# Attention with the probabilities as weights, 77-key heads in chunks of 128 positions, and expert registers loaded once per pair

**Profiler page.** How to read it: one execution, slowest core, us unless ns; L and a number is a source line. 1 busy time by engine, 2 the same in 40 slices (tenths; PEclk the granted TensorE clock), 3 DMA queues, 4 the chain that set the end, 5 groups by cost and what they waited for, 6 DMA issues and landing times.

```text
span 3921.0 us, 86854 instructions
## 1 busy us (share of the span) xinstructions
PE 3267.6 (83%) x30064; PEld 2328.5 (59%) x30064; DVE 2610.0 (67%) x5408; ACT 2162.6 (55%) x4381; POOL 1247.3 (32%) x1615
## 2 busy tenths in 40 slices
PE   7898888877878878998877877999887886777887
PEld 4566555566655546765655555667555665665565
DVE  8787877634468667566767756566876874525775
ACT  3556455566645546677544545667544654553554
POOL 3133324301243343123234334221334433304542
PEclk9999999888889989999989989999988998986899
DMA  6023100143200023311000013321000003440000
GB/s 261 2 85 122 72 3 16 54 120 100 66 13 3 19 63 104 93 48 45 12 21 15 1 51 104 84 61 56 18 21 20 5 24 91 118 120 25 18 2 12
DMA packets 211914, 212.93 MB, mean 54 GB/s; under 512 B 51808, under 2 KB 155168, under 8 KB 211232
## 3 DMA queue, kind: packets, MB, share of 16 engines
q1 hardware_dynamic: 203296, 190.58, 16.2%
q0 software_dynamic: 8192, 16.79, 1.4%
HBM read 135.98 MB, written 71.30 MB: 53 GB/s over the span
## 4 chain that ended last, share of the span: by engine, by line
PE 49%; DVE 18%; ACT 9%; issue 8%; SPq 8%; another core or an unknown queue 3%; DMA 3%; POOL 2%; ACTq 0%; DVEq 0%; POOLq 0%
PE ps L2082 12%; PE ps L2094 7%; PE ps L2072 6%; DVE mx L2464 4%; PE ps L2102 3%; PE ps L2164 3%; ACT pt L2308 3%; DVE pr L2470 3%; PE ps L2067 2%; PE ps L2041 2%; DMA block_rows<-sent 2%; PE ps L2114 2%; DVE kx L2613 1%; ACT xh L2264 1%
## 5 line engine op out<-in xcount | busy, mean ns | idle before, releaser
L2308 ACT ACTIVATE pt<-ps 77x512 f32<-77x512 f32 (+1 forms) x1408 | 770.8, 591 | 308.5 <-PE ps L2082 276.9
L2464 DVE TENSOR_REDUCE mx<-ps 128x8 f32<-128x616 f32 (+1 forms) x704 | 671.5, 954 | 367.8 <-PE ps L2072 328.3
L2317 ACT ACTIVATE og<-ps 128x256 f32<-128x256 f32 x704 | 268.9, 384 | 679.3 <-PE ps L2094 573.9
L2721 POOL TENSOR_TENSOR kx<-kT,in_tiles 128x308 f32<-128x308 f32 (+1 forms) x384 | 314.6, 819 | 824.3 <-PE ps L2072 716.2
L2082 PE MATMUL ps<-k_sb,pr 128*77 128x128 f32 (+1 forms) x3776 | 544.7, 288 | 33.3 <-DVE pr L2470 10.6
L2082 PEld LDWEIGHTS ps<-k_sb,pr 128*77 128x77 f32 (+1 forms) x3776 | 431.5, 150 | 139.9 <-issue 77.3
L2094 PE MATMUL ps<-pt,v 77*16 77x128 f32 (+2 forms) x11264 | 458.9, 284 | 61.1 <-ACT pt L2308 26.8
L2470 DVE TENSOR_TENSOR pr<-ps,mx 128x616 f32<-128x616 f32 (+1 forms) x472 | 450.3, 954 | 16.2
L2072 PE MATMUL ps<-kx,qT 32*128 32x308 f32 (+2 forms) x2816 | 372.0, 561 | 62.1 <-ACT pt L2308 20.0
L2094 PEld LDWEIGHTS ps<-pt,v 77*16 77x16 f32 (+2 forms) x11264 | 255.9, 99 | 234.8 <-issue 124.2
L2689 POOL TENSOR_SCALAR dt_p<-mv 128x4 f32<-128x4 f32 (+1 forms) x144 | 35.1, 244 | 1004.5 <-DVE mv L2423 1002.1
(11 more groups left out here) (207 smaller groups left out, 5508.3 us busy)
## 6 DMA issues: line engine op xcount, KB each, us to landing
w_up<-weights SPq DMA_DIRECT2D x160, 256.0 KB
w_down<-weights SPq DMA_DIRECT2D x160, 256.0 KB
sent<-block_hid SPq DMA_DIRECT2D x42, 512.0 KB, 13.3
made<-block_hid SPq DMA_DIRECT2D x42, 512.0 KB, 14.7
block_rows<-sent SPq DMA_DIRECT2D x160, 64.0 KB
b_down<-expert_b SPq DMA_DIRECT2D x160, 64.0 KB
made<-block_out SPq DMA_DIRECT2D x160, 64.0 KB
cT<-ctx_cols SPq DMA_DIRECT2D x32, 154.0 KB, 3.1
```

The lines of the kernel that those rows point to most:

```text
L2308: go_act(pt[s][0:keys, q % 2, :], p[0:keys, :], ACT.Exp, scale=t.scale).then_inc(probsT_ready.sem, 1)
L2317: go_act(og[:, s % S, 2 * h * L:2 * (h + 1) * L], p[:, 0:2 * L], ACT.Copy)\
L2464: link(v_.tensor_reduce(m, tile, AX.X, ALU.max, negate=True))
L2721: tell(pool, g_.tensor_tensor(spread_keys[s][:, pl.slot(step, 2), 0:4 * keys].rearrange("p (h k) -> p h k", h=4), kT[s][:, b * keys:(b + 1 ...
```

**Timings so far.**

| what | before |
|---|---|
| time, median of 3 runs (lowest to highest) | 3915.07 us (3913.23 to 3928.28) |
| the profiled execution: its time; its span | 3922.75 us; 3921.0 us |
| mean granted TensorE clock, share of full speed | 0.921 |
| TensorE matmul busy (share of the span) | 3267.6 us (83%) |
| TensorE weight load busy | 2328.5 us (59%) |
| VectorE busy | 2610.0 us (67%) |
| ScalarE busy | 2162.6 us (55%) |
| GpSimd busy | 1247.3 us (32%) |

**Computes.**

```python
def _attn(q, k, v, causal):
    s = jnp.einsum('blhd,bmhd->bhlm', q, k)
    ...
    p = jax.nn.softmax(s, axis=-1)
    return jnp.einsum('bhlm,bmhd->blhd', p, v)
...
    h1 = jax.nn.gelu(jnp.einsum('nd,efd->enf', hf, fc1_w) + fc1_b[:, None, :], approximate=False)
    eo = jnp.einsum('enf,edf->end', h1, fc2_w) + fc2_b[:, None, :]
    gathered = eo[idx_f, jnp.arange(N)[:, None], :]
    mixed = (gathered * gates_f[..., None]).sum(axis=1).reshape(x.shape)
    return x + mixed
```

**Patch.** Four things. In every attention the mix takes the probabilities of a head as weights and the values, with the column of ones, as the moving operand, for all heads of a batch in one step; its result has queries on partitions, and the copy on ScalarE and the turn back on TensorE are gone. In the three attentions of 16 heads over 77 keys ("flat"), four heads make 308 positions, which are turned in three chunks of 128, 128 and 52; the values of the four heads stand as blocks in a matrix that ScalarE fills with zeros and ones ("blank") and six transfers fill with values ("chunk"), and one accumulation over three chunks mixes four heads into 36 columns. SyncE loads two registers at once, one time per pair, for rows and for experts, and the fetch for a pair is issued one step earlier. The planner's assumed durations and its tuned priorities are replaced.

```diff
+        self.flat = name in ('L0c', 'L1c', 'L3c')
...
+    if t.flat:
+        values = [("blank", a, s)] + values + [("chunk", a, s)]
...
-        if 2 <= n:
+        if 2 <= n and units[n - 2][1] == t.halves - 1:
             out.append(("mix", a, s, *units[n - 2]))
...
     out = [("table", g), ("fetch", g, 0), ("take", g, 0, 0), ("take", g, 0, 1), ("take_down", g, 0), ("block_turn", g, 0)]
+    out += [("fetch", g, 1)]
     for p in range(PAIRS):
         more = p + 1 < PAIRS
-        out += [("fetch", g, p + 1)] if more else []
         for j in range(2):
             out += [("block_up", g, p, j)] + ([("take", g, p + 1, j)] if more else [])
         out += [("block_turn", g, p + 1)] if more else []
+        out += [("fetch", g, p + 2)] if p + 2 < PAIRS else []
         out.append(("block_down", g, p))
...
     if kind == "turn":
-        return [(P, 0.45), (A, 0.5)]
+        return [(P, 0.34), (A, 0.39)] if t.flat else [(P, 0.45), (A, 0.5)]
     if kind == "mix":
-        return [(P, 0.56), (A, 0.27)]
+        return [(P, 1.45 if t.flat else 1.92 if t.heads == 16 else 0.98)]
     if kind == "regroup":
-        return [(P, 0.11 * t.quads + 0.09), (V, 0.62)]
+        return [(V, 0.62)]
+    if kind == "blank":
+        return [(A, 1.25)]
+    if kind == "chunk":
+        return [(Y, 2.0)]
...
+        turned = Ring([(pt[s][:, 0, :], pt[s][:, 1, :], og[:, s, :], hT[s][:]) for s in range(S)])
...
-                    at = [nc.sync.value_load(row_of[0:1, g, n:n + 1], min_val=0, max_val=2 * REGION - L) for n in (2 * p, 2 * p + 1)]
+                    _, at = nc.values_load_multi_w_load_instructions(row_of[0:1, g, 2 * p:2 * p + 2], [mybir.EngineType.SP], min_val=0, max_val=2 * REGION - L)
+                    rows_at[g, p] = at
...
-                    n = 2 * p + j
-                    e = nc.sync.value_load(expert_of[0:1, g, n:n + 1], min_val=0, max_val=NE - 1)
+                    if j == 0:
+                        _, of = nc.values_load_multi_w_load_instructions(expert_of[0:1, g, 2 * p:2 * p + 2], [mybir.EngineType.SP], min_val=0, max_val=NE - 1)
+                        experts_at[g, p] = of
+                    e = experts_at[g, p][j]
...
+                    if t.flat:
+                        for c in range(3):
+                            n = min(128, 4 * keys - c * 128)
+                            i = tr(p[0:n, c * L:(c + 1) * L], rows[:, c * 128:c * 128 + n], ident)
+                        i.then_inc(shifted_turned.sem, 1)
+                        continue
                     for j in range(4):
-                        c = (4 * (q % 2) + j) * keys
-                        i = tr(p[0:keys, j * L:(j + 1) * L], shifted[s][pl.slot(unit, 3)][:, c:c + keys], ident)
+                        i = tr(p[0:keys, j * L:(j + 1) * L], rows[:, j * keys:(j + 1) * keys], ident)
...
-                    for q in range(2):
-                        pe.wait_ge(*probsT_ready(a, s, b, 2 * h + q))
+                    for q in range(t.quads):
+                        pe.wait_ge(*probsT_ready(a, s, b, q))
+                        if t.flat:
+                            for c in range(3):
+                                n = min(128, 4 * keys - c * 128)
+                                i = mm(p[:, q * 36:(q + 1) * 36], turned[s][q][0:n, c * L:(c + 1) * L],
+                                       value_rows(s, c)[0:n, :, q * NB + b], start=c == 0, stop=c == 2)
+                            continue
                         for j in range(4):
-                            n = b * t.heads + 8 * h + 4 * q + j
-                            i = mm(ps[32 * j:32 * j + t.slot, pl.banks[step][0], q * L:(q + 1) * L], heads_of(s, t)[0:keys, n, :],
-                                   pt[s][0:keys, q, j * L:(j + 1) * L], start=True, stop=True)
+                            n = 4 * q + j
+                            i = mm(p[:, n * t.slot:n * t.slot + t.width + 1], turned[s][q][0:keys, j * L:(j + 1) * L],
+                                   heads_of(s, t)[0:keys, b * t.heads + n, 0:t.width + 1], start=True, stop=True)
                     i.then_inc(mixed.sem, 1)
-                elif kind == "regroup":
-                    a, s, b = args
-                    t, keys = of_attention(a)
-                    pe.wait_ge(*gathered(a, s, b, t.halves - 1))
-                    for q in range(t.quads):
-                        i = tr(p[:, q * L:(q + 1) * L], og[:, s % S, q * L:(q + 1) * L], ident)
-                    i.then_inc(regrouped.sem, 1)
...
-                    go_act(pt[s][0:keys, q % 2, :], p[0:keys, :], ACT.Exp, scale=t.scale).then_inc(probsT_ready.sem, 1)
-                elif kind == "mix":
-                    a, s, b, h = args
-                    t, keys = of_attention(a)
-                    act.wait_ge(*mixed(*args))
-                    if b and not h:
-                        act.wait_ge(*regrouped(a, s, b - 1))
-                    elif a and not h:
-                        act.wait_ge(*regrouped(a - 1, s, NB - 1))
-                    go_act(og[:, s % S, 2 * h * L:2 * (h + 1) * L], p[:, 0:2 * L], ACT.Copy)\
-                        .then_inc(gathered.sem, 1)
+                    high, wide = (128, 3 * L) if t.flat else (keys, 4 * L)
+                    go_act(turned[s][q][0:high, 0:wide], p[0:high, 0:wide], ACT.Exp, scale=t.scale).then_inc(probsT_ready.sem, 1)
+                elif kind == "blank":
...
+                    go_act(value_blocks(s), blanks[:].unsqueeze(2).broadcast_to([128, 81, 16]), ACT.Copy).then_inc(blanked.sem, 1)
...
-                    dve.wait_ge(*regrouped(a, s, b))
+                    dve.wait_ge(*mixed(a, s, b, t.halves - 1))
```

More of the change, by code:

```diff
@@ L231, in parts @@
     kind, n = step[0], NB * L
-    if kind in ("project", "rope", "values", "spread", "scores", "soft", "turn", "mix", "regroup", "out"):
+    if kind in ("project", "rope", "values", "spread", "scores", "soft", "turn", "mix", "regroup", "out", "blank", "chunk"):
         t = ATT[step[1]]
@@ L240, in parts @@
     if kind in ("keep", "give", "take_down"):
-        return [(Y, {"keep": 0.3, "give": 0.6, "take_down": 0.8}[kind])]
-    if kind in ("fetch", "take"):
-        return [(Y, 0.5)]
+        return [(Y, {"keep": 0.3, "give": 1.1, "take_down": 2.2}[kind])]
+    if kind == "fetch":
+        return [(Y, 1.9)]
+    if kind == "take":
+        return [(Y, 1.9 - 0.8 * step[3])]
     if kind == "clear":
@@ L305 @@
 HOP = 0.1
-LAND = {"load": 2.7, "reload": 2.7, "keep": 2.5, "context": 2.8, "fetch": 2.6, "take": 4.0, "take_down": 4.0, "give": 2.5, "scatter": 2.5,
+LAND = {"chunk": 2.8, "load": 2.7, "reload": 2.7, "keep": 2.5, "context": 2.8, "fetch": 2.3, "take": 3.2, "take_down": 3.2, "give": 2.5, "scatter": 2.5,
         "gather": 2.5, "store": 2.5}
@@ L336, in inputs_of @@
     kind, args = step[0], step[1:]
-    if kind in ("project", "rope", "values", "bias", "spread", "scores", "soft", "turn", "mix", "regroup", "out"):
+    if kind in ("project", "rope", "values", "bias", "spread", "scores", "soft", "turn", "mix", "regroup", "out", "blank", "chunk"):
         a, s = args[:2]
@@ L379, in inputs_of @@
         return out
+    if kind == "blank":
+        return [(None, ("mix", a - 1, s, NB - 1, ATT[a - 1].halves - 1), P)]
+    if kind == "chunk":
+        return [(None, ("blank", a, s), None), (None, ("values", a, s), None)]
+    if kind == "spread" and t.flat and not args[2]:
+        return [(None, (t.project, a, s, "k"), None), (None, ("scores", a - 1, s, NB - 1), None)]
     if kind == "spread":
@@ L390, in inputs_of @@
         return ([(None, ("soft", a, s, *units[n]), None)]
-                + ([(A, ("mix", a, s, *units[n - 1]), P)] if n >= 1 else []))
+                + ([(A, ("mix", a, s, args[2] - 1, t.halves - 1), P)] if args[2] else [])
+                + ([(A, ("values", a, s), P)] if args[3] == 3 and not args[2] else []))
     if kind == "mix":
-        return ([(None, ("turn", *args[:3], 2 * args[3] + q), None) for q in range(2)]
-                + [(None, ("values", a, s), None)]
-                + ([(A, ("regroup", a, s, args[2] - 1), P)] if args[2] and not args[3] else []))
+        return ([(None, ("turn", *args[:3], q), None) for q in range(t.quads)]
+                + [(None, ("chunk" if t.flat else "values", a, s), None)])
     if kind == "regroup":
@@ L636 @@
 FOREVER = 1e9
[L637 to L656, removed]
@@ L658 @@
+AHEAD = {0: -0.2647, 1: 0.0145, 2: 0.4614, 3: -0.3368, 4: 0.2695, 5: 0.0668}
 STRETCH = 60
 CHANGES = [
[L660 to L682, removed]
@@ L700 @@
-    {"STAY": 0.0095, 4: -0.3677, "block_up": {A: -0.3754, P: -0.3754}, "clear": {Y: -39.818},
-     "combine": {V: -26.1167}, "context": {Y: -25.9617}, "conv": {A: 8.2911}, "count": {V: -0.122},
-     "decay": {A: -8.4022}, "decay_in": {G: 42.4722}, "fetch": {Y: -21.5801}, "gather": {G: -16.3096},
-     "give": {Y: -3.2754}, "hidden": {A: 0.681}, "keep": {Y: -9.9962}, "mix": {A: -0.1653}, "out": {V: 0.0235},
```

(115 more changed lines are left out.)

1599 lines of the change are left out of this document (742 added, 857 removed).

**Predicted.** The prediction took TensorE to bound the attention loop, busy 83% of the span. Its +405 us, less about 150 for idle time, 50 for the clock and 100 for the experts, left +105, so 4020 us (3770 to 4230).

**Effect.** Change in run time: +23.6%.

| what | before | after |
|---|---|---|
| time, median of 10 runs (lowest to highest) | 3927.66 us (3913.23 to 3936.31) | 4847.86 us (4822.42 to 4890.17) |
| profiled execution: time; span | 3922.75; 3921.0 us | 4880.09; 4878.3 us |
| mean granted TensorE clock | 0.921 | 0.783 |
| TensorE matmul busy | 3267.6 us (83%) | 4480.7 us (92%) |
| TensorE weight load busy | 2328.5 us | 3580.1 us |

The ratio to before is 1.2361, with a 95% interval of 1.2315 to 1.2406. The forecast was 4020 us (3770 to 4230).

A forecast was written before the change was run, and what follows sets the result against it.

The forecast's parts named there:

- That few columns don't make a pass cheap: Mix on TensorE: the weight load sets a narrow product's time, estimated at 0.125 us a pass.
- The opposite case: Mix: loads with 9 or 36 moving columns stream at 0.06 us, ending near 3640 us; chance of faster 0.29.
- The size of the mix: Mix on TensorE: 9728 new passes at 0.125 us take 1216 us; the old mix's 459 us go.
- The sum: TensorE's terms for new mix, old mix, turn back and saved transpositions: 1216 - 459 - 241 - 111 = +405 us.
- The saved turns: Turns on TensorE: three transpositions in place of four per quad remove 768 of 0.145 us, 111 us.
- The clock: TensorE: fuller use should hold its clock higher, worth some 50 us.
- The experts: Experts' chain: register loads and the earlier fetch shorten it by an estimated 100 us.
- What the idle time took up: TensorE: about 150 us of added work fit into its 653 idle us, as round trips to ScalarE disappear.

**Why the prediction was wrong: the direction was right, the price of a pass and the clock were not.**

**Main cause.** The mix multiplies the probabilities with the values. Taking the probabilities as weights makes TensorE load 128 columns afresh for each narrow product: 9728 passes (two for each float32 product), paced by their loads wherever the rows have one size. They took 1619.6 us of TensorE, where the old mix and its turn back had taken 700.3 us. With one load for four heads, in a kernel that leaves out 6912 of these passes and with them three quarters of the mix, the time is 3624 us in place of 4848, 7.6% less than the kernel before. Three parts can be told apart. The short third chunk (52 positions beside chunks of 128) costs 434 us: with a third chunk of 128 positions the kernel took 4414 us; a share of this is the clock, which rose from 0.783 to 0.852. The lower clock that the narrow products bring costs 117 us more, net: with the moving columns repeated on top of the full chunks, the clock rose to 0.971 and the time fell to 4297 us, although the repeated columns made the products of the chunks 284 us dearer. What is left, 357 us or 9% over the kernel before (3940 us beside it) at a clock above that of before, holds these 284 us of the test itself, the loads and the experts' part, which weren't parted further: what narrow products with full chunks would cost at the upper clock is not shown.

**That few columns don't make a pass cheap: right.** At the full clock 30 passes with 9 columns took 3.31 us, 0.110 us each; the estimate was 0.125 us. With the columns repeated, 126 in place of 9, eight passes at that clock took 0.89 us as before, so the load sets the pass. The opposite case, 0.06 us and a time near 3640 us, did not occur (its own terms, 227 and 100 us off 3915 us, give 3588 us). The Trainium skill, "TensorE: Matmul & The Clock Gate", section "LDWEIGHTS (loading the stationary operand)", says that a load's time goes with the columns and not with the rows, and gives columns/1.2 ns, by which 107 ns for 128 columns is an estimate. On the rows the trace agrees: loads of 128 columns with 77 and with 128 rows are listed with 214 and 218 ns on average. The time from pass to pass at the full clock, 110 ns, is near the estimate; the listed time of one load is twice that, and at the lower clock a pass takes 190 ns, so there the measurement decides. How the time goes with the columns is not plain in the listed times: in the kernel before, loads of 16, 77 and 128 columns in mix and turns have 98, 154 and 145 ns on average.

**The size of the mix: the step that failed.** The sum had 9728 x 0.125 = 1216 us; the mix took 891.9 + 727.7 = 1619.6 us. The price of 0.125 us, read from other products of the kernel before, had been taken for all passes; they took 0.166 us on average. The chunk passes came to 0.194 us, which makes 316 us of the excess of 404, and the others to 0.142 us, 88 us: 0.110 us at the full clock, 0.190 us at the lower one. With the third chunk full, the chunk passes fell to 0.130 us: most of their excess came with the piece of 52 rows among those of 128, 0.26 us for each group of four heads at the full clock (six passes step by 0.93 us with it and by 0.67 us with the full chunk). The Trainium skill, "TensorEngine Tiling (Array Packing)", section "Key Properties", says that a change of tiling mode drains TensorE. The steps of 0.93 and 0.67 us agree with such a drain; no run shows the drain itself, nor that 52 rows are another mode than 128.

**The saved turns: wrong sign.** Three turns in place of four were to save 111 us. All turns together went from 822.2 to 915.8 us, where 711 us had been reckoned with. With the third piece of 128 positions in place of 52 they took 818.8 us; with that and a clock of 0.971 they took 681.8 us, and there the saving shows, in part by the clock. So the short piece and the lower clock ate it.

**The clock: wrong sign.** Fuller use was to hold TensorE's clock higher, worth 50 us. TensorE was fuller, 92% against 83%, and the granted clock fell from 0.921 to 0.783. Stretches with nothing but narrow products, without a gap, ran at 1.2 GHz: 21 passes in 4.00 us. Lines that were not changed paid as well: the 2816 passes of the scores went from 372.0 to 457.0 us, and all lines beside mix, turn back and turns, with the same number of instructions, rose by 200 us together.

**The experts: not shown.** Their part was to give 100 us. Alone in the kernel before, it made it 2.6% slower (4026.57 us): TensorE's wait for block rows fell from 141.3 to 25.1 us, and the SyncE queue's share of the chain that ended last from 8% to 4%, but the planner made another order from the new list of steps, and in 40 us near the end of the experts TensorE was busy for 12.5. That the order is the cause is likely and not shown. In the changed kernel TensorE is the bound, and what the part gives there was not measured.

**What the idle time took up: near, for reasons not shown.** TensorE's idle time fell by 256 us (653 to 398), where 150 were reckoned with, or 250 with the experts' 100; what took it up was not parted, and with TensorE the bound of the whole kernel it may be chance. Busy time +1213 less 256 is the +957 us of the spans. So the miss is busy time: +1213 us where the sum had +405, less 50 for the clock. Of these some 860 us, 404 lie in the mix, 205 in the turns, 200 in the other lines, and 50 are the clock's gain that did not come.
